# Rotary embedding through shifted partitions, one strided transfer per head stack, and units taken batch by batch

### What does this kernel compute?

```python
h = (emb[x] @ W + b) * sqrt(512)
# attention on layernorm(h): 16 heads of 32, causal
qkv = (x @ W_qkv.T + b_qkv).reshape(B, S, 16, 96)
q, k, v = jnp.split(qkv, 3, axis=-1)
rot = jnp.concatenate([-x_rope[..., 16:], x_rope[..., :16]], axis=-1)   # for q and for k
x_rope = x_rope * cos + rot * sin
attn = softmax(where(causal, -10000, q k^T / sqrt(32)), over keys)
h = h + (attn v) @ W_out.T + b_out
# then a mixture of 7 experts (3 of 7 per token) and one shared expert
h = h + ffn(layernorm(h))
```

### What does the change do?

The second projection with `wr` is gone. The columns of K and Q are laid out dimension-major (partition d x 4 + head), so that the two halves of a rotation are 64 partitions apart; VectorE multiplies with the cosines at once and with the sines in two calls of 64 partitions that write to the other half. ScalarE copies the high part of the whole half twice, the low part is taken in place, and one strided transfer per head moves its three parts into the stack. The sums are gathered to 128 x 16, inverted once, written to memory and read back in broadcast; `pvs` and `sums` have two buffers. Units run batch 0 first, then batch 1; the last unit's remaining maxima move into the unit before it, and the list of steps is spaced anew.

```diff
-            for i, w in enumerate((wq, wr)):
-                free(("proj", n, p), i)
-                products(pe, ring_bank(("proj", n, p), i)[:, :], ...)
+            free(("proj", n, p))
+            products(pe, ring_bank(("proj", n, p))[:, :],
+                     [(wq[:, 0, cols], rs[:, 0, at]), (wq[:, 0, cols], rs[:, 1, at]),
+                      (wq[:, 1, cols], rs[:, 0, at])]).then_inc(turned, 1)
...
# VectorE, a projection
-                        for i, dst in enumerate((rc, rn)):
-                            dve.wait_ge(turned, 2 * (o - 1) + i + 1)
-                            dve.tensor_tensor(dst[:, u, :], ring_bank((kind, n, p), i)[:, :],
-                                              cs[:, i, k * QB:(k + 1) * QB], ALU.mult).then_inc(rotated, 1)
+                        sent = before(n, what)
+                        if sent:
+                            dve.wait_ge(*sent)
+                        dve.wait_ge(turned, o)
+                        out, at = ring_bank((kind, n, what)), slice(k * QB, (k + 1) * QB)
+                        dve.tensor_tensor(rows, out[:, :], cs[:, 0, at], ALU.mult).then_inc(rotated, 1)
+                        for a in range(2):
+                            here, there = (slice(i * P // 2, (i + 1) * P // 2) for i in (a, 1 - a))
+                            dve.tensor_tensor(sines[there, :], out[here, :], cs[here, 1, at], ALU.mult
+                                              ).then_inc(rotated, 1)
...
# ScalarE, a split
-                        act.activation(hi[:, u, :], rc[:, u, :], ACT.Copy).then_inc(hi_ok, 1)
-                    elif kind == "top":
-                        act.activation(dst, rc[h * DK:(h + 1) * DK, p % 2, :], ACT.Copy).then_inc(top_ok, 1)
+                        for dst in (high, copy):
+                            act.activation(dst.bitcast(F32R), rows, ACT.Copy).then_inc(hi_ok, 1)
...
# transfers
+                        for h in range(HPG):
+                            dst = q3t[0:KS, u, k, h, :] if j == 0 else k3t[0:KS, u, h, k * QB:(k + 1) * QB]
+                            sp.dma_start(dst.bitcast(F32), src[h:P:HPG, :, :]).then_inc(stacked[what][u], 16)
+                    elif kind == "norm":
+                        if what == "gather":
+                            sp.dma_start(few[:, :], sums[0:P:DK, o % 2, :].rearrange("h (q c) -> h q c", q=DK)
+                                         ).then_inc(few_in, 16)
+                        elif what == "rec":
+                            sp.dma_start(t["recs"][o].rearrange("(p c) -> p c", p=P), few[:, :]).then_inc(rec_out, 16)
+                        elif what == "spread":
+                            src = t["recs"][o].rearrange("(h n) -> h n", n=QB).unsqueeze(1).broadcast_to([HPG, DK, QB])
+                            sp.dma_start(sums[:, o % 2, :], src).then_inc(rec_in[o % 2], 16)
...
-        every = [(b, g) for g in range(GROUPS) for b in range(BATCH)]
+        every = [(b, g) for b in range(BATCH) for g in range(GROUPS)]
-        BEATS = 4
+        BEATS = 5
```

More of the change, by code:

```diff
@@ L50, in phase_a @@
 def phase_a(nc, t, keep):
-    ident, rt, rs, wq, wr, w2 = (keep[n] for n in ("ident", "rt", "rs", "wq", "wr", "w2"))
+    ident, rt, rs, wq, w2 = (keep[n] for n in ("ident", "rt", "rs", "wq", "w2"))
     with ExitStack() as ctx:
@@ L141, in squares_of, with folded, fold_of @@
             return sum(n < end for n in own)
+        def folded(part, j):
+            at = wq[:, part, j * D:(j + 1) * D]
+            return at if j == 2 else at.rearrange("p (g d h) -> p g d h", d=DK, h=HPG)
+        def fold_of(j):
+            return pw[j][:, :] if j == 2 else pw[j][:, :].rearrange("p (g h d) -> p g d h", d=DK, h=HPG)
         def wait_squares(eng, n):
@@ L215, in _ @@
                 root_of(GT - 1)
[L216 to L224, removed]
+                pool.wait_ge(rstd_ok, GT)
             @block.tensor
@@ L535, in phase_b @@
         e = [pair[:, 0, :, :], pair[:, 1, :, :], keep["e_room"]]
[L536 to L539, removed]
+        pvs = sb("pvs", [P, 2, QB], F32)
+        sums = sb("sums", [P, 2, QB], F32)
+        few = sb("few", [P, HPG * QB // P], F32)
+        rot = [keep["turned"], sb("rot", [P, 3, QB], F32)[:, :, :]]
         set_ = sem("set")
@@ L546, in phase_b @@
         hi_ok = sem("hi_ok")
-        top_ok = sem("top_ok")
         lo_ok = sem("lo_ok")
-        stacked = [[[sem(f"stacked{j}{k}{b}") for b in range(BATCH)] for k in range(2)] for j in range(2)]
+        lo_dve = sem("lo_dve")
+        stacked = [[sem(f"stacked{p}{u}") for u in range(2)] for p in range(2 * NQ)]
         v_ps = sem("v_ps")
         v_act = sem("v_act")
-        v_dve = sem("v_dve")
         smax = sem("smax")
@@ L564, in phase_b @@
         sum_out = sem("sum_out")
+        few_in = sem("few_in")
         rec_ok = sem("rec_ok")
+        rec_out = sem("rec_out")
+        rec_in = [sem(f"rec_in{u}") for u in range(2)]
         norm = sem("norm")
@@ L572, in phase_b @@
         rt, w2 = keep["rt"][0:EMBX, :, :], keep["w2"]
-        wh, wl = ([q3t[:, 0, r, c, :] for c in range(DC)] for r in range(2))
+        wh, wl = ([rs[:, r, c * D:(c + 1) * D] for c in range(DC)] for r in range(2))
         order = [*range(TPB), *range(TPB + SPB, TILES), *range(TPB, TPB + SPB)]
@@ L660, in beside @@
         def beside(n):
-            out = spread(n, scores_of(0, 0), 0.02, 0.30) + [(0.36, ("maxima", n, 0))]
             if n + 1 == UNITS:
-                out += [(0.0, ("out_load", n, 0))] + [(0.12 + 0.06 * c, ("out_w", n, c)) for c in range(DC)]
+                out = [(0.01 + 0.02 * c, ("out_w", n, c)) for c in range(DC)]
                 for k, i in enumerate(range(-3, BEATS)):
                     own = beat(i)
-                    out += [(0.40 + 0.085 * (k + j / len(own)), step) for j, step in enumerate(own)]
+                    out += [(0.04 + 0.115 * (k + j / len(own)), step) for j, step in enumerate(own)]
@@ L670, in beside @@
                 return sorted(out, key=lambda step: step[0])
-            for p, (start, split) in enumerate(((0.0, 0.1), (0.12, 0.22), (0.35, 0.45), (0.55, 0.65))):
+            last = n + 2 == UNITS
+            out = spread(n, scores_of(0, 0), 0.02, 0.27) + [(0.33, ("maxima", n, 0))]
+            for p, (start, split) in enumerate(((0.0, 0.1), (0.10, 0.20), (0.25, 0.35), (0.45, 0.55))):
                 out += [(start, ("proj", n + 1, p)), (split, ("split", n + 1, p))]
-                out += [(split + 0.02 * (h + 1), ("top", n + 1, (p, h))) for h in range(HPG)]
@@ L674, in beside @@
-            out += spread(n + 1, scores_of(1, 0), 0.42, 0.66) + spread(n + 1, scores_of(1, 1), 0.66, 0.88)
-            out += [(0.885, ("combine", n + 1, 0)), (0.92, ("maxima", n + 1, 1))]
+            ends = (0.35, 0.60, 0.88) if not last else (0.30, 0.52, 0.74)
+            out += spread(n + 1, scores_of(1, 0), *ends[0:2]) + spread(n + 1, scores_of(1, 1), *ends[1:3])
+            out += [(ends[2] + 0.005, ("combine", n + 1, 0)), (ends[2] + 0.04, ("maxima", n + 1, 1))]
+            if last:
+                out += spread(n + 1, scores_of(0, 0), 0.78, 0.94) + [(0.97, ("maxima", n + 1, 0))]
+                out += [(0.80, ("out_load", n, 0))]
@@ L676, in beside @@
             return sorted(out, key=lambda step: step[0])
         def opening():
[L681 to L687, removed]
+            value = iter(range(TILES))
@@ L688, in opening @@
+            out = [("proj", 0, 0), ("proj", 0, 1), ("split", 0, 0)]
+            out += [("value", 0, next(value)) for _ in range(2)]
+            out += [("proj", 0, 2), ("split", 0, 1), ("proj", 0, 3)]
+            out += [("value", 0, next(value)) for _ in range(2)]
+            out += [("split", 0, 2)]
+            out += [("value", 0, next(value)) for _ in range(2)]
+            out += [("split", 0, 3)]
             out += [("value", 0, next(value)) for _ in range(2)]
@@ L694, in opening, with normalise, half_no @@
             return out + [("value", 0, v) for v in value]
[L696 to L701, removed]
+        def normalise(n, Q):
+            out = [[] for _ in range(16)]
+            for at, what in ((0, "gather"), (6, "rec"), (9, "spread"), (15, "scale")):
+                out[at].append(("norm", n, (Q, what)))
+            return out
+        def half_no(n, Q):
+            return n * NQ + turn(Q)
         def attend(n):
@@ L707, in attend @@
             work = sum(QB - offset(i) for i in range(NB))
-            out, at, parts = [], 0.0, []
+            out, at = [], 0.0
             for i in range(NB):
@@ L723, in attend @@
                             assert not parts
-                            parts = [("norm", behind[0], (blocks[behind[1]][0], r)) for r in range(RECS)]
+                            parts.extend(normalise(behind[0], blocks[behind[1]][0]))
                     if parts:
-                        out.append(parts.pop(0))
-            assert not ready and not parts
+                        out += parts.pop(0)
+            assert not ready
```

(131 more changed lines are left out.)

80 lines of the change are left out of this document (28 added, 52 removed).

### What did one profiled run look like?

One profiled execution on the slowest core, in us unless ns is written; L12 is line 12 of the kernel. 1 busy time (PEld: TensorE's weight loads), 2 busy tenths in 40 slices (PEclk: granted clock), 3 DMA queues, 4 the chain that ended last, 5 costly groups with the idle time before them and its releaser, 6 DMA issues.

```text
span 1220.4 us, 19756 instructions
## 1 busy us (share of the span) xinstructions
PE 1155.3 (95%) x6136; PEld 817.1 (67%) x6136; DVE 603.6 (49%) x1322; ACT 533.9 (44%) x969; POOL 380.0 (31%) x376
## 2 busy tenths in 40 slices
PE   5788999999999999998999999999999999999995
PEld 4554544444445445776788888888888888888883
DVE  4586777787777772554763464222332224222221
ACT  4357676676776765342212353222422224222221
POOL 7222333333333311211077113232232233232221
PEclk9899999999999999998999999999999999999998
DMA  5022121121211211422143668333353233333332
GB/s 166 18 70 53 27 62 35 36 52 40 49 45 27 62 45 44 173 105 78 53 143 84 212 220 276 57 57 67 76 138 66 53 57 66 53 61 62 53 61 27
DMA packets 53260, 95.38 MB, mean 78 GB/s; under 512 B 11080, under 2 KB 11336, under 8 KB 53016
## 3 DMA queue, kind: packets, MB, share of 16 engines
q1 hardware_dynamic: 36696, 60.78, 16.1%
q0 software_dynamic: 14144, 28.99, 13.3%
q10 hardware_dynamic: 2304, 4.20, 1.3%
HBM read 49.62 MB, written 27.37 MB: 63 GB/s over the span
## 4 chain that ended last, share of the span: by engine, by line
PE 51%; DVE 1%; DMA 0%; ACT 0%; issue 0%; POOL 0%; ACTq 0%; POOLq 0%; DVEq 0%
PE e_ps_g L46 16%; PE e_ps_u L46 15%; PE e_ps_y L46 15%; PE e_ps_h L1631 3%; PE e_ps_x L1594 2%; DMA out<-shared,e_pairs 0%; POOL out L1555 0%; DVE e_hs L1736 0%; ACT L1290 0%; DVE r_eqt L1317 0%; DVE r_gts L1319 0%; DVE r_eq L1316 0%; DVE r_gt L1315 0%; DVE r_rank L1320 0%; DVE e_xl L1708 0%
## 5 line engine op out<-in xcount | busy, mean ns | idle before, releaser
L1555 POOL DMA_INDIRECT out<-shared,e_pairs x54 | 86.8, 1608 | 336.9 <-ACT shared L1652 308.4
L46 PE MATMUL e_ps_g<-W,e_xh 128*128 (+1 forms) x560 | 180.9, 404 | 2.3 <-DVE e_xl L1708 2.3
L46 PE MATMUL e_ps_y<-W,e_hh 128*128 (+1 forms) x560 | 178.3, 399 | 1.8 <-DVE e_hl L1744 1.8
L46 PE MATMUL e_ps_u<-W,e_xh 128*128 (+1 forms) x560 | 172.5, 389 | 0.0
L1736 DVE TENSOR_TENSOR e_hs<-e_ps_u,e_sg 128x512 f32<-128x512 f32 x70 | 48.4, 691 | 230.9 <-PE e_ps_u L46 230.7
L938 PEld LDWEIGHTS b_sc_t<-W 97*128 97x128 f32 x384 | 69.0, 190 | 138.1 <-ACT b_e L1056 74.2
L938 PE MATMUL b_sc_t<-W 97*128 97x512 f32 (+3 forms) x384 | 146.6, 408 | 7.9 <-ACT b_e L1056 5.8
L1056 ACT ACTIVATE b_e<-b_sc_t 128x512 f32<-128x512 f32 (+3 forms) x256 | 120.1, 485 | 76.4 <-PE b_sc_t L938 73.6
L1121 DVE CUSTOM_DVE_ANT_0 b_ring<-b_ring,mask_q 128x128 f32<-128x128 f32 (+3 forms) x256 | 118.8, 516 | 34.1 <-PE b_ring L918 33.3
L46 PEld LDWEIGHTS e_ps_u<-W,e_xh 128*128 128x128 f32 x560 | 105.1, 188 | 22.0 <-issue 0.3
L918 PE MATMUL b_ring<-W 96*128 96x512 f32 (+3 forms) x384 | 114.2, 354 | 2.0 <-DVE b_mx L1118 0.9
(11 more groups left out here) (210 smaller groups left out, 1826.4 us busy)
## 6 DMA issues: line engine op xcount, KB each, us to landing
shared<-in_w SPq DMA_DIRECT2D x14, 1024.0 KB, 7.0
W<-W SPq DMA_DIRECT2D x128, 64.0 KB, 2.0
W<-b_lo SPq DMA_DIRECT2D x128, 64.0 KB, 2.0
out<-shared SPq DMA_DIRECT2D x32, 256.0 KB, 3.0
shared<-in_wg SPq DMA_DIRECT2D x7, 1024.0 KB, 8.3
xn<-shared SPq DMA_DIRECT2D x16, 256.0 KB, 2.1
shared<-out ACTq DMA_DIRECT2D x16, 256.0 KB, 3.2
shared<-in_qkv_w SPq DMA_DIRECT2D x12, 256.0 KB, 3.7
```

The lines of the kernel that those rows point to most:

```text
L46: last = pe.matmul(out, l, r, start=(i == 0), stop=(i == len(terms) - 1))
L1555: pool.indirect_dma_start(out=t["out"], out_offset=bass.IndirectOffsetOnAxis(ap=pairs[:, a.at, 0:1], axis=0), in_=y[:, a.u, :], in_offset= ...
```

### How fast was the old version?

| | |
|---|---|
| median of 3 runs | 1222.66 us (1217.88 to 1225.05) |
| the profiled execution | 1222.47 us, span 1220.4 us |
| TensorE busy | 1155.3 us, 95% |
| VectorE busy | 603.6 us, 49% |
| ScalarE busy | 533.9 us, 44% |
| GpSimd busy | 380.0 us, 31% |

### Did it help?

Slower: a run takes 4.6% more time than it did.

The changed kernel takes 1278.51 us (1276.44 to 1279.89); its time over that of the kernel before is 1.046, with a 95% interval of 1.0428 to 1.0492. It is slower by 55 us than the kernel before (1223.51 us), where 29 us less were forecast.

What follows compares the result with a forecast made beforehand. The prediction took TensorE to bound the attention. It summed 20.5 us of removed products, 4 us in the opening and 4 us from fewer waits and earlier output tiles to 28.5 us saved, giving 1194 us, range 1181 to 1206 us.

Steps and rivals of the forecast that it cites:

- TensorE work taken out should come off the end almost in full: Attention, 106 to 500 us: TensorE busy 384.91 of 394 us, largest recorded wait 5.8 us, so removed work shortens the kernel.
- 28.5 us gained: Whole kernel: 20.5 us of removed products, 4 us in the opening, 4 us from fewer waits and earlier output tiles.
- strongest risk: Later halves: projection waits for a half's stack to land, holding TensorE 1 us or more in each of 28; slower 0.03.
- 96 x 0.214 = 20.5 us: Swapped-weight products: 96 matmuls removed, priced at the expert stretch's 214 ns each; 84 (18 us) in the saturated stretch.
- The rival: Attention, set up in the follow-up experiments: swapped-weight products kept the clock up, without them it falls everywhere; no chance given.
- VectorE's slack: Attention, 106 to 500 us: VectorE, like ScalarE, was said to have over 100 us of slack.
- forecast 4 us shorter: Opening, a dependency chain: 4 us counted because ScalarE loses four 32-row copies a half and gains one 128-row copy.
- the first stacks land some 5 us earlier: Opening: four ScalarE copies of 625 ns per half replaced by one 128-row copy, so stacks land some 5 us earlier.
- a part of 4 us from output tiles mixed in earlier: 520 to 580 us: first-batch output tiles mixed earlier fill part of TensorE's 7.5 us idle; 4 us together with fewer ScalarE waits.

### Why was the prediction wrong?

**The main cause.** The changed kernel is slower because its new list of steps puts the first scores of the second 512 rows so early in a unit (one batch and four heads) that the stack they read, the parts of a half laid out by four transfers, has not landed. TensorE, which takes its steps in order, stands there for up to 3.8 us in each unit (17.1 us in seven waits) and then runs at half clock. With these scores moved later, and nothing else, the kernel fell from 1278.5 to 1240.5 us: 38 of the 72 us that separate it from the kernel before with only the second product taken out (1206.3 us). The attention's granted clock went from 0.91 to 0.98.

**The step that failed.** The forecast said that TensorE work taken out should come off the end almost in full, since TensorE's recorded waits were small. Those were the waits of the old list. It counted the products that left a unit and put the waits that the new places in the list would make at nothing, without setting these places against the chain that must fit between them. In place of 28.5 us gained, the waits at the stack and what came with them cost 38 us, by the run with these scores moved later.

**The chain was not longer, the room for it was shorter.** The chain of a half (K or Q of 512 tokens) runs from its product through VectorE's multiplications, GpSimd's sum, ScalarE's copies of the high part and GpSimd's subtraction of the low part to four transfers. In the changed kernel 13.6 us pass from a half's product (268.05 us) to the first score that waits for it (281.69). The list gives that chain the share from 0.10 to 0.35 of a unit, which is 11.7 us at 46.7 us a unit, the pace with the second product gone; the old list had 0.12 to 0.42, 14.7 us of a 49.0 us unit. The lines of the kernel before show a half's product, its last transfers and the first score that reads them:

```profile
247.13 0.84 PE L46 MATMUL b_ring<-W 128*128 128x512 f32 x3
...
257.00 2.49 SPq L786 DMA_DIRECT2D W<-b_lo  x4
...
261.69 0.63 PE L918 MATMUL b_ring<-W 96*128 96x512 f32 x2
```

There a transfer landed 2.0 us (median) after its issue, so the old chain took some 13.7 us, by an estimate from these lines, and the score came 14.6 us after the product and did not wait. Most of the missing room is the new spacing and not the work removed: the old share of 0.30 would still be 14.0 us of a 46.7 us unit.

**A wait was priced at its length.** The forecast named landings as its strongest risk, but at the rewriting of a projection's buffer, 28 times, and at 1 us or more each (28 times 1 us on top of its 1194 us is 1222 us, not the 1230 us that it gave). The landing that counted was at the scores, and a wait cost more than itself. In the attention of the changed kernel 33.6 us were idle, against 13.9 us in the kernel before without its second product, while the clock withheld (its distance from 1, times the stretch) 0.09 x 453.7 = 41 us against 0.01 x 392.6 = 4 us: 20 us more of waits came with 37 us more of lost clock. The Trainium skill, "TensorE: Matmul & The Clock Gate", section "HAM oscillation — how this bites in real kernels", tells of a loop that waits for transfers and so starts each next piece of work at the low level. This trace agrees in that low stretches follow the waits (3.4 and 6.8 us at 1.2 GHz in one unit), but here the waits were of 0.75 to 1.94 us, and two of the three were for VectorE and not for a transfer.

**The saving itself was real, and a little oversized.** The forecast took 96 x 0.214 = 20.5 us off the end. Taking the second product out of the old kernel, with its old list, gave 1222.9 to 1206.3 us, 16.6 us; the attention shrank from 408.6 to 392.6 us. (The rotation of that kernel lacks its swap.) So the reading that TensorE bounds the attention was right for the old list. The rival, that the clock had been held up by those products, is refuted from two sides: without them the old kernel runs at 0.99, and with each product issued twice the changed kernel stays at 0.92 and takes 1291.4 us.

**The shift by partitions costs a VectorE operation, and that was left out.** Two operations of 64 partitions take 689 ns each, one of 128 takes 692 ns. A half's product now holds its PSUM bank for three operations, 2.1 us, and the scores that share the ring of four banks wait for it. With one operation for the sines the time of the kernel with the later scores fell from 1240.5 to 1218.7 us: 22 us for the third operation. (The rotation of that kernel lacks its swap.) That it is the held bank which costs, and not VectorE coming later to the row maxima, is read from what the scores wait for (11.4 us for the sines, 1.8 us with one operation); no run parts the two. How much of the 22 us is clock is not settled either. The forecast had no term for this and counted on VectorE's slack, which is there on average (busy 266.89 of 453.7 us); what counts is when it gives the bank back.

**The opening was forecast 4 us shorter and is 5 us longer.** The forecast had the first stacks land some 5 us earlier, because ScalarE copies less; its own rows give 1.9 us a half (four copies of 625 ns less one). The copies are gone, but the first scores start at 75.60 us where they started at 74.12 us. One buffer now holds all three parts of a half, so the third half's product on VectorE waits until the first stack has left, and the second half's low part stands behind it. The lines of the changed kernel, in order of time:

```profile
67.19 0.69 DVE L1120 TENSOR_TENSOR shared<-b_ring,shared 128x512 f32<-128x512 f32 x1 [4.95 <-DMA W<-shared]
...
69.35 0.69 DVE L1129 TENSOR_TENSOR b_rot<-b_rot 128x512 fp32r<-128x512 f32 x1
...
70.07 2.49 SPq L811 DMA_DIRECT2D W<-b_rot  x4
...
71.19 1.15 ACT L1054 ACTIVATE shared<-shared 128x512 fp32r<-128x512 f32 x2 [7.35 <-POOL shared L870]
...
72.88 1.65 PE L46 MATMUL b_acc_v<-W 128*128 128x512 f32 x3 [7.82 <-ACT shared L1057]
...
75.60 3.01 PE L942 MATMUL b_ring<-W 96*128 96x512 f32 x5
```

VectorE waits 4.95 us for the transfer, and the second stack's transfers are issued only at 70.07 us. ScalarE stands 7.35 us in order behind the sum, and the value products, whose evictions are now all ScalarE's, wait 7.82 us. This is read from the trace; no run took it away.

**The tail did not gain.** The forecast had it gain a part of 4 us from output tiles mixed in earlier; it is 70.0 us where it was 65.8, although it holds 27 matmuls fewer. VectorE stands up to 7 us at the last reciprocals, whose gather was issued behind the 3 MB of expert weights. In the kernel with the later scores, the weights loaded behind the gather gave a tail of 63.6 and not 69.1 us; what that is worth in the whole time (1238.0 against 1240.5 us) is not settled.

What stays open: some 12 us between the kernel with both the later scores and the single sine product (1218.7 us) and the old one without its second product (1206.3 us). Their profiles are 17.0 us apart: 1.4 us lie before the first transposed score (96.0 against 94.6 us), 5.2 us in the tail (69.9 against 64.7 us) and 10.0 us in the attention (402.6 against 392.6 us), which holds 28 matmuls more, some 6 us at 0.214 us each. The rest was not separated. That the batch order of the units has no cost of its own was not tried alone.

### What carries over to other kernels?

When the list of a saturated in-order engine is spaced anew, or work leaves it, its later steps come earlier, and the chains through other engines and transfers do not get shorter with it: set the length of each chain (here 13.6 us) against the room that the new list gives it (11.7 us) before adding up what was removed. Price a wait of TensorE at its own length and at the half clock that can follow it; here the second was the larger (37 us against 20). And for a buffer that several engines share, count how long each holds it, not how busy it is.

### What was not expected of the hardware?

- Waits of 0.75 to 1.94 us in a unit were followed by 3.4 to 6.8 us at 1.2 GHz, in a kernel whose TensorE is 92% busy. The length of a wait did not settle it: in the kernel with the later scores two waits of 1.06 and 0.75 us stood ahead of a low stretch in one unit (granted clock 0.90 from 145 to 162 us) and the same two ahead of none in another (1.00 from 395 to 412 us), with TensorE busy for 15.19 of 17 us in both.
- A VectorE operation on 64 partitions took as long as one on 128 (689 and 692 ns for 512 elements each).
- A small gather issued 0.55 us after the last of three loads of 1 MB on the same queue started its reader 9.4 us later (518.15 to 527.58 us); the gather of the half before it took 1.9 us (507.09 to 508.94 us). The Trainium skill, "DMA: Bandwidth & Descriptors", section "Queues, rings and completion order", says that each transfer engine takes a ring's descriptors in order; the 9.4 us agree with that.
